# Long attention: one ones product per entry over one running sum, two of six pair sums on VectorE

### What does this kernel compute?

```python
scores = jnp.einsum('bhsr,bhlr->bhsl', q_r, k_r)
attn = jax.nn.softmax(scores, axis=-1)
ctx_c = jnp.einsum('bhsl,bld->bhsd', attn, kv_r)
```

### What was edited?

The pair sums of pairs 2 and 4 are made by VectorE (`lend`) into two new buffers, at steps 3 and 5, ahead of VectorE's other work that follows there. GpSimd makes the other four pair sums and adds all six pairs up in one running sum, double buffered over entries. TensorE makes one ones product per entry in place of two: the one at step 5 is gone, the one at step 1 of the next entry multiplies the whole sum. The exponential waits for VectorE's sum where its slot was read by VectorE.

```diff
     NP, PW = 4, 2 * S
     NM, MW = 3, L // 3
     MP = 2 * NP * NM
-    PAIRS, SLOTS, SUMS = KC // 2, 6, 2
-    LONG = 4
+    PAIRS, SLOTS, ADDS = KC // 2, 6, KC // 2 - 1
+    LENT = (2, 4)
+    OWN = tuple(i for i in range(PAIRS) if i not in LENT)
     LAG = 2
     AHEAD = 4
     PARTS = (slice(0, 3 * S), slice(3 * S, 6 * S), slice(6 * S, W))
...
         sb, ps = arrays_of(nc, ctx, f"at{layer}")
         qr, qh, ql = sb("qr", [128, 2, W], F32R), sb("qh", [128, 2, W], F32R), sb("ql", [128, 2, W], F32R)
         p = sb("p", [KP, SLOTS, 2, W])
-        pp = sb("pp", [KP, 4, 2, W])
+        pp = sb("pp", [KP, 6, 2, W])
         mx3, mx = sb("mx3", [PW, 2, MP]), sb("mx", [PW, 2, 2 * NP])
         shift, pick = sb("shift", [128, 2, W], F32R), sb("pick", [128, KP], F32R)
         own = sb("own", [64 + NP, NP])
...
                 low(0, 0)
 
                 def step(b, u, j):
+
                     for i in range(PAIRS):
-
-                        g, first = (0, i == 0) if i < LONG else (1, i == LONG)
-                        slot = g if first else 2 + i % 2
-                        pool.wait_ge(exped.sem, exped.at(b * KC + 2 * i + 2))
-                        if first and not early(b, 1):
-                            pool.wait_ge(dened.sem, dened.at(b * SUMS + g - 1))
-                        if i % 2 and not (early(b, 1) and i == 1):
-                            pool.wait_ge(summed.sem, summed.at(b * (PAIRS - SUMS) + (0, 1, 3)[i // 2]))
-                        nc.gpsimd.tensor_tensor(pp[:, slot, :, :], p[:, 2 * i % SLOTS, :, :], p[:, (2 * i + 1) % SLOTS, :, :],
-                                                ALU.add).then_inc(paired.sem, 1)
+                        if i in LENT:
+                            slot = 4 + LENT.index(i)
+                            pool.wait_ge(lent.sem, lent.at(b * len(LENT) + LENT.index(i) + 1))
+                        else:
+                            slot = u if i == 0 else 2 + OWN.index(i) % 2
+                            pool.wait_ge(exped.sem, exped.at(b * KC + 2 * i + 2))
+                            if i == 0 and not early(b, 2):
+                                pool.wait_ge(dened.sem, dened.at(b - 1))
+                            if i == 1 and not early(b, 1):
+                                pool.wait_ge(summed.sem, summed.at(b * ADDS))
+                            if i > 1:
+                                pool.wait_ge(summed.sem, summed.at(b * ADDS + i - 1))
+                            nc.gpsimd.tensor_tensor(pp[:, slot, :, :], p[:, 2 * i % SLOTS, :, :], p[:, (2 * i + 1) % SLOTS, :, :],
+                                                    ALU.add).then_inc(paired.sem, 1)
 
                         if i == 1 and not late(b, B - 1):
                             low(b + 1, 1 - u)
-                        if not first:
-                            pool.wait_ge(paired.sem, paired.at(b * PAIRS + i + 1))
-                            nc.gpsimd.tensor_tensor(pp[:, g, :, :], pp[:, g, :, :], pp[:, slot, :, :], ALU.add).then_inc(summed.sem, 1)
+                        if i:
+                            if i not in LENT:
+                                pool.wait_ge(paired.sem, paired.at(b * len(OWN) + OWN.index(i) + 1))
+                            if i > 1:
+                                pool.wait_ge(summed.sem, summed.at(b * ADDS + i - 1))
+                            nc.gpsimd.tensor_tensor(pp[:, u, :, :], pp[:, u, :, :], pp[:, slot, :, :], ALU.add).then_inc(summed.sem, 1)
                 loops(pool, step)
 
             @block.tensor
...
                         last = nc.tensor.matmul(cx[64 * z:64 * z + 64, 0, 0:W], v[:, u, c, :], p[:, c % SLOTS, z, :], start=c == 0, stop=c == KC - 1)
                     last.then_inc(valued.sem, 1)
 
-                def total(b, u, i):
-
-                    pe.wait_ge(summed.sem, summed.at(b * (PAIRS - SUMS) + (LONG - 1 if i == 0 else PAIRS - SUMS)))
+                def total(b, u):
+
+                    pe.wait_ge(summed.sem, summed.at((b + 1) * ADDS))
                     for z in range(2):
-                        last = nc.tensor.matmul(cx[64 * z:64 * z + 64, 1, 0:W], ones[:, :], pp[:, i, z, :],
-                                                start=i == 0, stop=i == SUMS - 1)
+                        last = nc.tensor.matmul(cx[64 * z:64 * z + 64, 1, 0:W], ones[:, :], pp[:, u, z, :], start=True, stop=True)
                     last.then_inc(dened.sem, 1)
 
                 def values(b, u, j, i):
...
                         elif not early(b, 1):
                             values(b - 1, 1 - u, j + u - 1, i - LAG + PAIRS)
                             if i == LAG - 1:
-                                total(b - 1, 1 - u, 1)
-                        if i == PAIRS - 1:
-                            total(b, u, 0)
+                                total(b - 1, 1 - u)
                         if i == PAIRS - 1 and not late(b, B - 1):
                             rows(b + 1, 1 - u)
                 loops(pe, step)
                 for i in range(LAG):
                     values(B - 1, 1, B // 2 - 1, PAIRS - LAG + i)
-                total(B - 1, 1, 1)
+                total(B - 1, 1)
 
             @block.scalar
             def _(act):
...
 
                 def keep(b, u):
                     act.wait_ge(valued.sem, valued.at((b + 1) * KC))
-                    act.wait_ge(dened.sem, dened.at((b + 1) * SUMS))
+                    act.wait_ge(dened.sem, dened.at(b + 1))
                     if not early(b, 2):
                         act.wait_ge(freed.sem, freed.at(b - 1))
                     nc.scalar.copy(cs[:, u, :, :], cx[:, :, 0:W]).then_inc(kept.sem, 1)
...
                         if not (early(b, 1) and c < SLOTS):
                             act.wait_ge(valued.sem, valued.at(b * KC + c - SLOTS + 1))
                             lag_b, lag_c = (b, c - SLOTS) if c >= SLOTS else (b - 1, c - SLOTS + KC)
-                            act.wait_ge(paired.sem, paired.at(lag_b * PAIRS + lag_c // 2 + 1))
+                            if lag_c // 2 in LENT:
+                                act.wait_ge(lent.sem, lent.at(lag_b * len(LENT) + LENT.index(lag_c // 2) + 1))
+                            else:
+                                act.wait_ge(paired.sem, paired.at(lag_b * len(OWN) + OWN.index(lag_c // 2) + 1))
                         nc.scalar.activation(p[:, c % SLOTS, :, :], sc[0:KP, c % 2, :, 0:W], ACT.Exp).then_inc(exped.sem, 1)
                         if c == 1 and not late(b, B - 1):
                             high(b + 1, 1 - u)
...
                     dve.wait_ge(recip.sem, recip.at((b + 1) * len(PARTS)))
                     nc.vector.tensor_tensor(of_batch(K.cT, b), by_head(cs[:, u, 0, :]), by_head(rden[:, :]), ALU.mult).then_inc(freed.sem, 1)
 
+                def lend(b, i):
+
+                    if not early(b, 1):
+                        dve.wait_ge(summed.sem, summed.at((b - 1) * ADDS + i))
+                    dve.wait_ge(exped.sem, exped.at(b * KC + 2 * i + 2))
+                    nc.vector.tensor_tensor(pp[:, 4 + LENT.index(i), :, :], p[:, 2 * i % SLOTS, :, :], p[:, (2 * i + 1) % SLOTS, :, :],
+                                            ALU.add).then_inc(lent.sem, 1)
+
                 for m in range(MP):
                     maximum(0, 0, m)
                 combine(0, 0)
...
                         if i < PAIRS - 1 and not late(b, B - 1):
                             for m in range(4):
                                 maximum(b + 1, 1 - u, AHEAD + 4 * i + m)
+                        if i - 1 in LENT:
+                            lend(b, i - 1)
                         if i == 0 and not early(b, 2):
                             normalize(b - 2, u)
                         if i >= LAG and i < LAG + len(PARTS) and not early(b, 1):
```

More of the change, by code:

```diff
@@ L638, in attend @@
     nc = K.nc
-    names = ("const", "qround", "qhigh", "qlow", "scored", "exped", "valued", "paired", "summed", "dened", "kept", "freed", "maxed", "maxread",
+    names = ("const", "qround", "qhigh", "qlow", "scored", "exped", "valued", "paired", "lent", "summed", "dened", "kept", "freed", "maxed", "maxread",
              "maxcomb", "rowed", "shifts", "recip")
-    (const, qround, qhigh, qlow, scored, exped, valued, paired, summed, dened, kept, freed, maxed, maxread, maxcomb, rowed, shifts, recip) = (
+    (const, qround, qhigh, qlow, scored, exped, valued, paired, lent, summed, dened, kept, freed, maxed, maxread, maxcomb, rowed, shifts, recip) = (
         K.count(f"at_{n}") for n in names)
@@ L951, in _ @@
                 normalize(B - 1, 1)
-    for c, n in ((const, 8), (cleared, 1), (qround, B), (qhigh, B), (qlow, B), (scored, B * KC), (exped, B * KC), (valued, B * KC), (paired, B * PAIRS),
-                 (summed, B * (PAIRS - SUMS)), (dened, B * SUMS), (kept, B), (freed, B), (maxed, B * MP), (maxread, B * MP), (maxcomb, B), (rowed, B),
```

(2 more changed lines are left out.)

### Where does the old version spend its time?

How to read it: one execution, slowest core, us unless ns; L and a number is a source line. 1 busy time by engine, 2 the same in 40 slices (tenths; PEclk the granted TensorE clock), 3 DMA queues, 4 the chain that set the end, 5 groups by cost and what they waited for, 6 DMA issues and landing times. The chain is left out here.

```text
span 2878.2 us, 42725 instructions
## 1 busy us (share of the span) xinstructions
PE 2486.7 (86%) x14903; PEld 1714.4 (60%) x14903; DVE 1694.1 (59%) x2616; ACT 921.1 (32%) x1239; POOL 1498.0 (52%) x865
## 2 busy tenths in 40 slices
PE   1489799999769989999999968886878889999964
PEld 0365355555559988755555467776555755555542
DVE  3655577777223333367777527993757367777647
ACT  0110244444223333134444413221311134444412
POOL 3335388888325544068888804440200048888810
PEclk9999699999879999789999969996589779999976
DMA  8500444443064342324444115311030134444210
GB/s 271 198 20 1 86 114 112 107 100 82 5 160 118 112 127 64 74 68 97 110 112 108 32 54 139 100 43 18 8 103 0 43 81 107 97 97 112 65 44 13
DMA packets 110732, 244.61 MB, mean 85 GB/s; under 512 B 45495, under 2 KB 69031, under 8 KB 109249
## 3 DMA queue, kind: packets, MB, share of 16 engines
q1 hardware_dynamic: 106088, 224.74, 31.2%
q10 hardware_dynamic: 4536, 18.43, 1.7%
HBM read 223.50 MB, written 19.64 MB: 84 GB/s over the span
## 5 line engine op out<-in xcount | busy, mean ns | idle before, releaser
L896 DVE TENSOR_REDUCE at_mx<-at_pm 112x1 f32<-112x500 f32 x1152 | 722.5, 668 | 266.0 <-PE at_pm L757 265.6
L736 POOL TENSOR_TENSOR at_pp<-at_p 125x896 f32<-125x896 f32 x288 | 632.2, 2196 | 207.8 <-ACT at_p L879 207.6
L879 ACT ACTIVATE at_p<-at_sc 125x896 f32<-125x896 f32 x576 | 498.1, 916 | 633.8 <-PE at_sc L791 633.6
L802 PE MATMUL at_cx<-at_p,keys_v 125*64 125x448 f32 x2304 | 495.7, 551 | 0.0
L743 POOL TENSOR_TENSOR at_pp<-at_pp 125x896 f32<-125x896 f32 x192 | 406.0, 2115 | 11.5
L757 PE MATMUL at_pm<-keys_kr,at_qr 64*112 64x500 f32 x1152 | 307.1, 465 | 25.6 <-DVE at_mx L896 11.3
L757 PEld LDWEIGHTS at_pm<-keys_kr,at_qr 64*112 64x112 f32 x1152 | 147.3, 178 | 232.6 <-DVE at_mx L896 169.8
L802 PEld LDWEIGHTS at_cx<-at_p,keys_v 125*64 125x64 f32 x2304 | 140.2, 136 | 209.2 <-issue 170.3
L782 PE MATMUL at_sc<-at_qh,keys_kh 64*125 64x448 f32 x1152 | 222.3, 371 | 0.0
L791 PE MATMUL at_sc<-at_shift,at_pick 64*125 64x448 f32 x1152 | 220.2, 367 | 0.0
L784 PE MATMUL at_sc<-at_ql,keys_kh 64*125 64x448 f32 x1152 | 219.5, 367 | 0.0
(11 more groups left out here) (334 smaller groups left out, 4310.6 us busy)
## 6 DMA issues: line engine op xcount, KB each, us to landing
keys_kr<-keys_turned_high SPq DMA_DIRECT2D x96, 375.0 KB, 8.8
keys_kh<-keys_turned_high SPq DMA_DIRECT2D x96, 375.0 KB, 5.1
keys_kl<-keys_turned_low SPq DMA_DIRECT2D x96, 375.0 KB, 7.2
keys_v<-keys_roped SPq DMA_DIRECT2D x48, 375.0 KB
ex0s_cx<-choice SPq DMA_DIRECT2D x16, 448.0 KB, 4.7
fold_wo<-in_wo SPq DMA_DIRECT2D x3, 2048.0 KB, 12.6
fold_wq<-in_wq SPq DMA_DIRECT2D x3, 2048.0 KB, 22.4
keys_turned_high<-rk_th ACTq DMA_DIRECT2D x8, 750.0 KB, 5.1
```

The source lines that it names most:

```text
L736: nc.gpsimd.tensor_tensor(pp[:, slot, :, :], p[:, 2 * i % SLOTS, :, :], p[:, (2 * i + 1) % SLOTS, :, :], ALU.add).then_inc(paired.sem, 1)
L802: last = nc.tensor.matmul(cx[64 * z:64 * z + 64, 0, 0:W], v[:, u, c, :], p[:, c % SLOTS, z, :], start=c == 0, stop=c == KC - 1)
L879: nc.scalar.activation(p[:, c % SLOTS, :, :], sc[0:KP, c % 2, :, 0:W], ACT.Exp).then_inc(exped.sem, 1)
L896: nc.vector.tensor_reduce(mx3[:, u, at:at + 1], pm[0:PW, m % 2, 0:MW], AX.X, ALU.max).then_inc(maxread.sem, 1)
```

### How fast was the old version?

| | before |
|---|---|
| median of 3 runs (lowest to highest) | 2874.54 us (2867.74 to 2874.75) |
| profiled execution, its own time | 2880.09 us |
| its span | 2878.2 us |
| PE / DVE / ACT / POOL busy | 86% / 59% / 32% / 52% |
| DVE L896, maximum of a piece, x1152 | 722.5 us, 668 ns each |
| POOL L736, pair sum, x288 | 632.2 us, 2196 ns each |
| POOL L743, running sum, x192 | 406.0 us, 2115 ns each |
| PE L757, maximum pieces, x1152 | 307.1 us, 465 ns each |

### What did the forecast say?

TensorE was taken as the limit, busy for all of the 50 us. Waits of 1.8 us against 0.92 us removed gave 0.9 us more per entry, 41 us in about 46 entries, from 2874.5 to about 2914; predicted 2912 us, range 2862 to 2942.

### Faster or slower?

The edit cost 2.1% of the run time.

The changed kernel took 2933.76 us (median, 2928.54 to 2938.36) against 2873.05 us: ratio 1.0214, 95% interval 1.0187 to 1.0241. It is slower by about 61 us. The forecast was 2912 us with a range up to 2942.

The account below looks back on a forecast made before the run.

Parts of the forecast that it names:

- the two additions stop TensorE for 0.9 us each: VectorE's additions ahead of the reads of slots 8 and 10: 1.1 us each against 0.15 to 0.2 us slack.
- 0.92 us for the product taken away: TensorE in long attention: one ones product fewer per entry saves 0.92 us, in 48 entries 44 us.
- an addition holding GpSimd up changes little: VectorE's additions beside GpSimd's in long attention: a held-up GpSimd costs little, since the totals are not waited for; no size given.
- totals (the products with ones) are not waited for: Ones products on TensorE: GpSimd is off the path and the one product left comes late enough for its last sum.
- The rival that the queues would hide the waits: Maximum pieces on TensorE: waits hidden, only the removed product counts, about 2835 us; chance of faster 0.14.

### Why the prediction got the direction and missed a term

**The main cause.** In long attention TensorE is the limit, and it makes the maximum pieces of the next entry (the products whose maxima VectorE takes) into two banks that VectorE has to read first. The change put two additions of 1.08 to 1.19 us on VectorE ahead of such reads, at places with 0.14 and 0.17 us of slack. TensorE waits 0.99 us behind the first and 0.40 us behind the second, in each entry. That the place does it, and not the work, is shown by two runs: with only the second addition kept, the kernel took 2891.57 us with the addition ahead of the four reads and 2853.16 us with it between them, and each engine had the same operations to do. With neither addition on VectorE both waits were gone and the kernel took 2866.58 us.

**The forecast that the two additions stop TensorE for 0.9 us each** was right in kind and wrong in its split. The first stops it for 0.99 us. The second alone stops it for 1.18 us, of which 0.30 is a GpSimd addition that holds it up; behind the first it stops it for 0.40 us only. While TensorE stood still, VectorE did the reads of step 4 without the 0.57 us of idle time that it had there in the kernel before, and had that time in hand at step 5 (1.19 less 0.17 of slack and 0.57 is 0.45, against 0.40 measured):

```profile
508.62 1.26 DVE L896 TENSOR_REDUCE at_mx<-at_pm 112x1 f32<-112x500 f32 x2 [0.57 <-PE at_pm L757]
```

Two waits on one queue within a step of each other don't add up. The sum was 1.8 us forecast, 1.39 measured.

**The forecast of 0.92 us for the product taken away** took its busy time. What counts is the distance between the starts around it, which fell from 2.41 to 1.66 us, so 0.75.

**The step that failed** is the sentence that an addition holding GpSimd up changes little. It looked at one direction only. VectorE's operations with two inputs in SBUF and GpSimd's additions exclude each other, and here GpSimd holds VectorE up: the normalisation of 128x448 took 1.84 us in place of 0.61, and TensorE waits 0.73 us behind it. Moving that one product to GpSimd took the wait away and brought the kernel from 2933.76 to 2907.95 us. The wait also eats the gain: with a second ones product put back (of a tile that needs no wait, its result unused), the kernel took 2936.06 us, as good as without it, because the product taken away had moved the normalisation nearer to the start of GpSimd's addition; with it back, 0.62 us of that addition are left when the normalisation starts, in place of 1.36, and the wait is gone. In short, in this kernel the 0.75 us of the removed product were given back by a collision of two engines off the limit, and the additions' waits, 1.39 us for 45 entries (63 us at most), are the loss.

The trace of the kernel before had the warning, in the lengths of the normalisation over its 48 entries, beside those of the changed kernel:

```profile
L922 DVE TENSOR_TENSOR cT<-at_cs,at_rden x48: 611/615/1431, 390.7 to 2750.2; 128x448 f32 x36, 128x448 f32<-128x448 f32 x12
```

```profile
L931 DVE TENSOR_TENSOR cT<-at_cs,at_rden x48: 624/1841/2537, 390.4 to 2800.6; 128x448 f32 x36, 128x448 f32<-128x448 f32 x12
```

The numbers are shortest, median and longest in ns. A tuned kernel shows 615 ns nearly always because its order happens to put the operation at a good moment; the 1416 to 1431 ns of three entries near layer ends say that a bad one costs 0.8 us and more.

**The forecast that totals (the products with ones) are not waited for** holds inside a layer, not at its end: the last entry's total waits 2.85 us for GpSimd's single chain, where it had waited 0.34. As one product less stands there too, each layer's end is 1.9 us longer, 5.8 us in three layers, a term left out.

The terms together: 0.9 us forecast for an entry against 1.36. That the measured time fell into the range up to 2942 us is luck in part: the waits behind the additions came out 0.4 us smaller than forecast, the gain 0.17 smaller, and the missing term of 0.73 stood against the first. The forecast sum itself gives some 2915 us, where 2912 was put down, and taking off 0.92 us for 48 entries gives 2830, not 2835; neither changes the outcome. The rival that the queues would hide the waits (2835 us) is refuted by the entries themselves.

**What stays open.** With all pair sums on GpSimd the entry fell by 0.56 us, which would be 25 us, but the median fell by 5 us only. In the trace the layer ends are 19.9 us longer and the three long attentions 10.7 us shorter in all. Whether the difference between 10.7 and 5 us is noise (the interval of the ratio allows 2 to 10 us) or lies outside the long attentions was not followed up.

### What carries over to other kernels?

Before putting work on an engine with time to spare, find whose reads stand behind it in program order, how many buffers the limiting engine has ahead of those reads, and the slack at that very place; the same addition cost 1.18 us ahead of four reads (0.30 of it as GpSimd held it up there) and nothing between them. Check every vector operation with two SBUF inputs against the GpSimd work that runs beside it, in the old order and the new, and take its longest length in the trace, not the median, as the least price of a bad phase (1.43 us in the trace before, 1.84 in the median after). Value what is removed from the limiting engine by the distance between the starts around it, and count entries or matmuls in a window, since a busy share of 98.6% hid entries that were 5% longer.

### What did the hardware show that was not expected?

VectorE's products of two SBUF tiles and GpSimd's additions don't share, they wait for one another, and the order of the start decides who waits. In the changed kernel the normalisation starts 0.74 us behind the start of GpSimd's addition and ends 0.49 us after that addition does (525.29 + 1.85 = 527.14 against 524.55 + 2.10 = 526.65). In the kernel before it starts 0.18 us behind, runs its normal 0.61 us (518.70 to 519.31), and GpSimd's addition takes 2.77 us in place of 2.1:

```profile
518.52 2.77 POOL L736 TENSOR_TENSOR at_pp<-at_p 125x896 f32<-125x896 f32 x1 [0.77 <-ACT at_p L879]
```

Over the 48 entries of both kernels, VectorE went first when it started at most 0.41 us behind GpSimd's record, and waited when it started 0.61 us or more behind. Over the seven kernels that have the normalisation on VectorE the border lies between 0.52 and 0.53 us, and of the normalisations that waited nearly all ended 0.48 or 0.49 us behind GpSimd's record. The Trainium skill's page "SBUF — State Buffer", section "SBUF: two separate sides", says that the port pair which the two engines share is an exclusive lock, held for the whole instruction, taken by whichever starts first, and names VectorE operations with two SBUF inputs among those that need it. The traces agree on the lock and on its length; on who is first, the record's start isn't the moment that decides, as GpSimd's began up to 0.41 us earlier and still lost. VectorE's maxima, which read PSUM, are not touched: in the changed kernel the 541 that ran wholly beside a GpSimd instruction took 664 ns in the mean, the others 668.
